# Windowed attention layers on eight cores: one mask matmul per PSUM bank, transposes moved, down projection moved

## The diff under test

The mask is written by one matmul for each PSUM bank, over the four heads in it, ahead of both halves of the scores; it was one for each half and bank, over two heads. The empty piece between "product" and "down" is gone. When "down" is next as a block begins, it stands right behind the scores, ahead of the maximum and the values, and that slot takes nothing else. Where no tiles of the next two phases can be placed, the first half of the transposes of the block before stands ahead of the exponential and of the slot's feed-forward piece.

```diff
 def ffn_pieces(l, s):
     return [[("mean", l, s)], [("variance", l, s)], [("normalise", l, s)],
-            *([("gate", l, s, m)] for m in range(len(HID_TILES))), [("gelu", l, s)], [("product", l, s)], [], [("down", l, s)]]
+            *([("gate", l, s, m)] for m in range(len(HID_TILES))), [("gelu", l, s)], [("product", l, s)], [("down", l, s)]]
...
-    turned = weighed = 0
+    turned = weighed = half_turned = 0
...
+    def feed(piece):
+        steps.extend(piece)
+        fed.update(step[1:] for step in piece if step[0] == "down")
...
+    def tiles_left(p):
+
+        return any(streams[q] and may_stream(q) for q in range(p + 1, min(p + PHASE_BUFFERS, len(PHASES))))
...
         for place in range(SLOTS):
             if place == 0:
-                steps += [("scores", j), ("max", j), ("values", j)]
+                steps.append(("scores", j))
+                if ffn and ffn[0][0][0] == "down":
+                    feed(ffn.pop(0))
+                    steps += [("max", j), ("values", j)]
+                    continue
+                steps += [("max", j), ("values", j)]
             elif place == 1:
                 if weighed < j - 1:
                     weigh()
+                if turned < j and not tiles_left(p):
+                    turn(0)
+                    half_turned = j
                 steps.append(("exp", j))
-            elif place == 2 and turned < j:
+            elif place == 2 and turned < j and half_turned < j:
                 turn(0)
...
-        maskqb = sb("maskqb", [BQ, 1 + len(BORDERS), QUADS, BK], BF16)
+        maskqb = sb("maskqb", [BQ, 1 + len(BORDERS), 4, BK], BF16)
...
+                    for r in range(2):
+                        nc.tensor.matmul(score_banks[0:queries, r, :].rearrange("p (h k) -> p h k", h=4)[:, :, 0:keys], identb2[0:queries, 0:queries],
+                                         maskqb[0:queries, mask_no(*PHASES[p][:2], k), :, 0:keys], start=True, stop=False)
                     for b in range(2):
-
-                        for r in range(2):
-                            nc.tensor.matmul(banks[0:queries, r, b, :, 0:keys], identb2[0:queries, 0:queries],
-                                             maskqb[0:queries, mask_no(*PHASES[p][:2], k), :, 0:keys], start=True, stop=False)
                         if b:
                             pe.wait_ge(half_scored, 2 * (j + 1))
...
-                                                          stop=f == 1 and d == QUADS - 1, tile_position=(row, 0))
+                                                          stop=b == 1 and f == 1 and d == QUADS - 1, tile_position=(row, 0))
```

More of the change, by code:

```diff
@@ L866, in fill @@
         if ffn:
-            piece = ffn.pop(0)
-            steps.extend(piece)
-            fed.update(step[1:] for step in piece if step[0] == "down")
+            feed(ffn.pop(0))
     for j, (p, k) in enumerate(ITEMS2):
@@ L1114, in _ @@
             gp.wait_ge(maskq_in, 16)
-            nc.gpsimd.tensor_copy(maskqb[:], maskq[:].unsqueeze(2).to_broadcast([BQ, 1 + len(BORDERS), QUADS, BK]))\
+            nc.gpsimd.tensor_copy(maskqb[:], maskq[:].unsqueeze(2).to_broadcast([BQ, 1 + len(BORDERS), 4, BK]))\
                 .then_inc(masks_ready, 1)
```

## What the kernel has to compute

```python
x = x + ga * causal_attention(layernorm(x) * (1 + ca) + sa)     # 16 heads of 64, 2048 tokens
h = layernorm(x) * (1 + cb) + sb
for i in range(6):                                              # the local layers
    h = attn_layer(shift_tokens(h), Wqkv[i], ...) + h
    h = ffn_layer(shift_tokens(h), ln_g[i], ln_b[i], W1[i], b1[i], W2[i], b2[i]) + h
x = x + gb * h

def attn_layer(x, Wqkv, qs, ks, Wo):       # 16 heads of 64, a window of 32
    q, k, v = split(x @ Wqkv, 3)
    q, k = rotary(l2norm(q) * qs), rotary(l2norm(k) * ks)
    sim = where(mask, -max, 8 * q @ k.T)   # each query sees itself and the 32 keys before it
    return (softmax(sim) @ v) @ Wo

def ffn_layer(x, ...):
    a, gate = split(layernorm(x) * g + b @ W1 + b1, 2)
    return (a * gelu(gate)) @ W2 + b2
```

## Baseline

| what | before |
|---|---|
| time, median of 3 (lowest to highest) | 1171.91 us (1162.08 to 1216.71) |
| the profiled execution: its own time | 1166.57 us |
| its span, slowest core | 1164.8 us (cores 1154.2 to 1164.8) |
| granted TensorE clock, cores | 0.900 to 0.910 |
| PE busy | 997.3 us (86%), 6246 matmuls |
| VectorE busy | 776.7 us (67%) |
| ScalarE busy | 524.3 us (45%) |
| GpSimd busy | 471.9 us (41%) |
| score matmuls, L1290 | 120.8 us, 1600 records, mean 298 ns |

### Its profile

How to read it: one execution, slowest core, us unless ns; L and a number is a source line. 1 busy time by engine, 2 the same in 40 slices (tenths; PEclk the granted TensorE clock), 3 DMA queues, 4 the chain that set the end, 5 groups by cost and what they waited for, 6 DMA issues and landing times. The chain is left out here.

```text
span 1164.8 us, 17782 instructions; the slowest of 8 cores (1154.2 to 1164.8 us)
## 1 busy us (share of the span) xinstructions
PE 997.3 (86%) x6246; PEld 670.0 (58%) x6246; DVE 776.7 (67%) x1132; ACT 524.3 (45%) x984; POOL 471.9 (41%) x406
## 2 busy tenths in 40 slices
PE   6649889988998899976888999899899898888796
PEld 3325445544654455534665677676776776775675
DVE  2756785678566867644763687578886886873483
ACT  3414344434443444432542456455655565653352
POOL 1204664366437634644431254334534433431130
PEclk9969999999998999986885799899998998986699
DMA  7165116311631163305000004000400400400000
GB/s 201 28 147 107 28 36 141 77 28 40 138 68 28 41 133 78 66 30 124 1 2 1 1 1 92 1 1 1 92 1 1 91 2 1 92 2 1 1 1 5
DMA packets 79303, 56.18 MB, mean 48 GB/s; under 512 B 56976, under 2 KB 66286, under 8 KB 76782
## 3 DMA queue, kind: packets, MB, share of 16 engines
q1 hardware_dynamic: 79216, 55.05, 21.6%
HBM read 23.44 MB, written 0.13 MB: 20 GB/s over the span
## 5 line engine op out<-in xcount | busy, mean ns | idle before, releaser
L426 ACT ACTIVATE pt<-ps 128x460 f32<-128x460 f32 (+3 forms) x256 | 129.6, 520 | 214.6 <-PE ps L559 138.8
L352 POOL TENSOR_TENSOR keysum<-pt,keysum 128x460 f32<-128x460 f32 (+3 forms) x148 | 167.8, 1134 | 112.7 <-ACT pt L426 103.2
L673 DVE TENSOR_REDUCE mpart<-ps 128x1 f32<-128x1024 f32 (+3 forms) x128 | 140.1, 1117 | 81.7 <-PE ps L533 74.9
L1138 POOL TENSOR_TENSOR probs<-probs,rden_l 96x1024 f32<-96x1024 f32 (+4 forms) x50 | 88.6, 1772 | 237.6 <-DVE rden_l L1447 237.5
L1129 POOL TENSOR_TENSOR rot<-parts 128x384 f32<-128x384 f32 (+6 forms) x96 | 103.2, 1080 | 153.4 <-DVE parts L1416 153.0
L558 PE MATMUL ps<-qx,kx 128*128 128x460 f32 (+3 forms) x256 | 115.3, 450 | 18.4 <-ACT qm L444 9.9
L1290 PE MATMUL ps<-qk 32*96 32x128 f32 (+4 forms) x1600 | 120.8, 298 | 0.0
L577 PE MATMUL ps<-pt,vv 128*64 128x460 f32 (+3 forms) x512 | 114.2, 559 | 0.0
L1247 PE MATMUL ps<-xa,shared_a 128*128 128x224 f32 (+12 forms) x384 | 91.8, 376 | 22.8 <-DVE xa L1398 7.1
L533 PE MATMUL ps<-kx,qx 128*128 128x512 f32 (+3 forms) x256 | 88.9, 433 | 25.9 <-DMA km<-shared_a 9.8
L1290 PEld LDWEIGHTS ps<-qk 32*96 32x96 f32 (+4 forms) x1600 | 97.4, 171 | 19.8 <-issue 11.2
(11 more groups left out here) (154 smaller groups left out, 1775.1 us busy)
## 6 DMA issues: line engine op xcount, KB each, us to landing
kx<-shared_a SPq DMA_DIRECT2D x24, 256.0 KB, 3.1
kx<-shared_b SPq DMA_DIRECT2D x24, 256.0 KB, 3.4
km<-shared_a SPq DMA_DIRECT2D x24, 256.0 KB, 4.0
shared_a<-in_Wqkv SPq DMA_DIRECT2D x24, 256.0 KB, 5.7
qx<-shared_c SPq DMA_DIRECT2D x64, 64.0 KB, 2.9
wv_l<-in_Wqkv SPq DMA_DIRECT2D x6, 512.0 KB, 6.5
wo_l<-in_Wo SPq DMA_DIRECT2D x6, 512.0 KB, 6.2
qm<-shared_c SPq DMA_DIRECT2D x32, 64.0 KB, 3.1
```

The source lines that it names most:

```text
L352: nc.gpsimd.tensor_tensor(out, new, old, ALU.mult if first else ALU.add).then_inc(summed[False], 1)
L426: nc.scalar.activation(pt[:, (KB * n + kb) % PT_BUFFERS, q], score_bank(x)[:, q], ACT.Exp, scale=DH ** -0.5).then_inc(pt_ready, 1)
L673: nc.vector.tensor_reduce(mpart[:, h % 2, i, k:k + 1], slot(n)[:, 0:k1 - k0], AX.X, ALU.max)\
L1138: nc.gpsimd.tensor_tensor(buf, buf, rden[0:queries, j % 2, :].unsqueeze(2) .to_broadcast([queries, HEADS_AT_ONCE, keys]), ALU.mult).then_i ...
```

## A guess before measuring

TensorE was taken as the busiest engine in the local layers (86%), with gaps from chains through ScalarE and VectorE. Terms +2 - 6.5 - 2.5 gave some 7 us under the profiled 1166.6 us; forecast 1161 us, range 1148 to 1176.

## Timing with the edit

Run time went up by 4.1%.

The kernel became slower: 1219.78 us against 1171.91 us, medians of all runs. The ratio of after to before is 1.0409, with a 95% interval of 1.0378 to 1.0441. In some executions of an eight-core program the cores of a die are granted a lower clock; the ratios here leave those out.

What follows compares the result with a forecast made beforehand.

Steps and rivals of the forecast that it cites:

- The masks: Ahead of the scores: masks hold them 0.2 us longer, second half restarts 0.17 us sooner; 2 us lost over 50 blocks.
- The transposes: Ahead of the output projection: transposes put in front fill TensorE's 0.64 us gap, about 0.45 us gained; 5 to 8 us in all.
- The down projection: Behind the scores: values and weighing cover the next layer's 1.48 us wait, TensorE waits for the product instead; 2 to 3 us gained.
- The other side of the prediction: Masks' drain not shortened, 1.5 us product stalls at eleven places holding up VectorE's maximum: 1185 us; slower by over 2%: 0.05.
- The delayed maximum has slack, as tile work follows.: VectorE's maximum, behind the moved down projection: its delay was taken to have slack; no size of its own given.

## Looking back

### Why the prediction was wrong

It forecast 1161 us (its sum, 7 us off the profiled execution, gives 1159.6); measured was 1219.78 us, 4.1% more than before. The main cause is the moved down projection: alone it cost 5.35%, and without it the other two parts together gained 0.6% (0.9938). Its cost has two parts. Standing earlier, it makes TensorE stand still for VectorE's product at nine places, 1.62 to 2.11 us in one piece, with the clock lower behind it: with masks and transposes changed and only the down projection moved, the next layer's q and k tiles being held where they were, the kernel took 1186.58 us (1.0156), against 1162.62 us with masks and transposes alone. And since a placed down projection frees those tiles, they too began a slot earlier; that brought the time from 1186.58 to 1219.78 us. By the ratios the two are 25 and 30 us, and the noise does not tell which is larger. The second holds one thing more: with the tiles free, the first transposes lose their early place in nine blocks.

- **The masks: about nothing, 0.04 us a block.** Right. Alone they gave 1.0003. Before, the second half of the scores began 1.39 us after the first (836.88 to 838.27). In the changed kernel, another block of 96 queries begins its scores 0.53 us after its masks and its second half 1.21 us after its first, where 0.51 and 1.22 were estimated. From the first mask to the end of the scores the block took 2.82 us before (836.57 to 839.39) and the other takes 2.86 us (947.77 to 950.63). The weight loading's idle time before the second halves rose from 4.9 to 16.3 us in sum and cost nothing, since the masks' columns had filled the same time.
- **The transposes: 5 to 8 us gained by filling the gap ahead of the output projection.** Right in mechanism, small in size: alone they took the ratio to 0.9866 (0.9794 to 0.9937), some 16 us. The waits in that gap fell from 7.6 to 1.1 us in sum, as the prediction had it; the transposes' own waits for ScalarE's copies fell by 4.9 us besides, and the rest is not accounted for. With the new masks beside them the ratio was 0.9938 (0.9916 to 0.9961); the two intervals overlap, and whether the masks cost something there stays open.
- **The down projection: some tenths of a microsecond gained at each of about eleven places, 2 to 3 us.** This is the step that failed. The trade was seen: TensorE would no longer wait 1.48 us for the layer's input, but for the product instead. In the waits' sums it did come out nearly even, 11.9 us less against 15.5 us more. But the new place lies ahead of the values and the weighing, the work that had covered the product until then, and the waits became longer pieces: 1.62 to 2.11 us, where those for the layer's input had been at most 1.6 us. What was left out is what such a wait leaves behind: in the block looked at the granted clock went from 1.00 to 0.50 for some 3 us of matmuls, while the wait of 1.14 us for the layer's input had left it at 1.00 there before. With the tiles held, the nine blocks with a moved down projection took 21 us longer than without the move; about half of that was the same matmuls at a lower clock (TensorE busy 151.5 us instead of 139.8), the rest standing still. The other side of the prediction named the stall, too: 1.5 us at eleven places, part of its 1185 us together with a loss by the masks. The stall cost 25 us with what hangs on it, the masks nothing, and the tiles were not in that account either.
- **"The delayed maximum has slack, as tile work follows."** Right for the time: with the maximum first again the ratio was 1.0392 instead of 1.0409, inside the interval.
- **What the prediction did not have at all** is that the placement of one step moves others. The rule was known, but nothing was drawn from it: the list of steps frees the next layer's tiles when "down" is placed. A slot earlier, one tile more falls into the block of the down projection, and one less into the block behind it. At the place looked at, that second block's TensorE work went from 9.10 to 7.33 us while it got no shorter (9.4 to 9.9 us), with VectorE busy in 9.87 of these 9.90 us. The block behind that has no tiles at all and ran at a granted clock of 0.62 instead of 1.00: 13.3 us instead of 8.9. Over the seven places of this kind, against the kernel with the tiles held, the blocks with a tile more took 15.6 us longer, those with a tile less were no shorter (63.5 and 63.4 us), and those behind them took 18.1 us longer.

Why the emptier block has holes is read from its timeline: a rescaling on VectorE fell beside GpSimd's work and took 3.41 us instead of 0.54, which pushed the maximum, the exponential and the transposes' copy back until TensorE stood still for 2.48 us. The Trainium skill says in "SBUF — State Buffer", under "Who interferes with whom", that a VectorE instruction with two SBUF inputs contends with a GpSimd instruction that reads SBUF. The rescaling has two such inputs, and its mean fits: 995 ns before, 1336 ns after, 975 ns with the tiles held. That this stretching is the first cause of those holes, and not only one of several, was argued from the traces and not tried.

The clock is part of the cost, but not one hole's clock alone: with filler matmuls ahead of every down projection the granted clock, in the block looked at, stayed at 1.00 through that wait and fell at the next hole instead, and the ratio went only from 1.0409 to 1.0328.

### What to carry to other kernels

Before a step of a hand-made order is moved, list what its placement allows or displaces, and compare the two step lists block by block; here some 30 of the 55 us lay in work that no line of the change names. A wait that is exchanged for another is not priced by the waits' sums: with the down projection behind the values instead of ahead of them these two waits summed to 21.4 us instead of 21.1, and the kernel took 1197.64 us instead of 1219.78. Ask what work covered the wait at the old place, how long a single hole gets at the new one, and whether the clock lasts through it. Where a chain of small operations limits a stretch, spare matrix work that lies in its gaps can be worth more than the same work done early.

### What the runs showed of the hardware that was not expected

- A hole of 1.85 us in TensorE's work was followed by matmuls at half clock: the values' matmul of 512 columns took 1.91 us there, 1.12 us at full clock in the next block.
- A rescaling of 384 elements a partition on VectorE took from 0.54 to 3.41 us, the long one ending 0.41 us behind GpSimd's work beside it.
- Taking the mask matmuls out from between the halves of the scores left TensorE's weight loading idle there for 16.3 us in sum, in 50 places, where it had been 4.9 us in 27, at no cost in time (1.0003).
